# Convolution block and routed experts on one core: warming matmuls and the first transposes, the last chunk's slots, and the paddings of list B in another order

### What is the reference?

```python
x = x + _L0_conv_ref(_ln_c(x), L0_conv_kernel, L0_conv_bias)
t = _to_tokens(x)
t = t + _L0_ffn_ref(_ln_t(t), L0_ffn_router_w, L0_ffn_w_gate, L0_ffn_w_up, L0_ffn_w_down)
x = _from_tokens(t, x)
```

```python
g = jnp.einsum('sd,edh->esh', flat, w_gate)
u = jnp.einsum('sd,edh->esh', flat, w_up)
y = jnp.einsum('esh,ehd->esd', jax.nn.silu(g) * u, w_down)
out = jnp.einsum('esd,se->sd', y, dense_w)
```

### What does the change do?

TensorE: the opening has eleven `keep_warm` matmuls in one row and no further ones between the centrings of experts 0 and 1 and the first transposes. Two `keep_warm` in place of four stand ahead of the first unit. `rank(LAST)` stands ahead of `down(0)` and `transpose_z(3)`. ScalarE: `router_blocks` stands ahead of `pad_both(0)`, and `weight_heads(0)` behind it. VectorE: `slots(LAST)` and `write_weights(LAST)` stand ahead of `add_rows(0)` and `z_tails(3)`; in step 4 `add_rows(2)` stands behind `z_tails(5)`. SP: the paddings of list B stand behind the loads of units 7 to 15, with those of units 16 to 18 behind them.

```diff
-            load_set(U1, U1 + 4, zsa, ROW_A, tab2, 2 * TILES)
+            load_set(U1, U2 - 3, zsa, ROW_A, tab2, 2 * TILES)
             for e in range(1, E):
                 sp.dma_start(zsb[bass.ds(ends_at[E + e], P), :], nulls[:]).then_inc(b_padded, 16)
-            load_set(U1 + 4, U2, zsa, ROW_A, tab2, 2 * TILES + 8)
+            load_set(U2 - 3, U2, zsa, ROW_A, tab2, 2 * TILES + 2 * (U2 - 3 - U1))
...
             pe.wait_ge(ident_ready, 1)
-            keep_warm(ps_y1, 5)
+            keep_warm(ps_y1, 11)
             centre_router()
             centre(0)
             centre(1)
-            keep_warm(ps_y1, 4)
             transpose_x(0)
...
             transpose_z(0)
-            keep_warm(ps_y0, 4)
+            keep_warm(ps_y0, 2)
...
                     gate_up(u, 0, at[u])
+                if u == 2:
+                    rank(LAST)
                 if u == UNITS - 1:
...
                     transpose_z(u + 1)
-                if u == 2:
-                    rank(LAST)
...
             normalise_x(0)
-            weight_heads(0)
+            router_blocks()
             act.wait_ge(pads_zeroed, 2)
             pad_both(0)
-            router_blocks()
+            weight_heads(0)
             weight_heads(1)
...
             gated(1)
+            slots(LAST)
+            write_weights(LAST)
             for u in range(2, UNITS + 2):
                 if u == TABLE_UNIT + 1:
                     full_row()
-                add_rows(u - 2)
+                if u != TABLE_UNIT:
+                    add_rows(u - 2)
                 if u + 1 < UNITS:
                     z_tails(u + 1)
-                if u == 2:
-                    slots(LAST)
-                    write_weights(LAST)
+                if u == TABLE_UNIT:
+                    add_rows(u - 2)
                 if u < UNITS:
                     gated(u)
```

### What did one profiled run look like?

How to read it: one execution, slowest core, us unless ns; L and a number is a source line. 1 busy time by engine, 2 the same in 40 slices (tenths; PEclk the granted TensorE clock), 3 DMA queues, 4 the chain that set the end, 5 groups by cost and what they waited for, 6 DMA issues and landing times.

```text
span 208.0 us, 4522 instructions
## 1 busy us (share of the span) xinstructions
PE 188.4 (91%) x1184; PEld 162.6 (78%) x1184; DVE 120.9 (58%) x484; ACT 112.8 (54%) x251; POOL 125.8 (60%) x143
## 2 busy tenths in 40 slices
PE   5999999999999999979998999999999999998400
PEld 4677699989988877869877998999898889997300
DVE  5255778657568877875654555655655555654300
ACT  2378476457543136646655666666665666665100
POOL 6504055786577577477657577633577777776710
PEclk9999999999999999999999999999999999999965
DMA  5999900101011155335696345652333654621100
GB/s 175 341 393 387 310 2 2 53 30 53 28 46 38 40 139 127 96 118 158 199 228 182 101 129 155 193 162 82 78 95 94 174 153 132 171 88 48 50 15 0
DMA packets 22407, 26.34 MB, mean 127 GB/s; under 512 B 4192, under 2 KB 16996, under 8 KB 22384
## 3 DMA queue, kind: packets, MB, share of 16 engines
q1 hardware_dynamic: 18032, 17.46, 29.3%
q0 software_dynamic: 4064, 8.60, 12.1%
q10 hardware_dynamic: 288, 0.01, 0.1%
HBM read 15.84 MB, written 11.41 MB: 131 GB/s over the span
## 4 chain that ended last, share of the span: by engine, by line
PE 74%; DMA 6%; POOL 6%; issue 4%; SPq 3%; DVE 2%; POOLq 1%; ACT 0%; ACTq 0%
PE ps_gu L347 20%; PE ps_y L451 12%; PE ps_gu L433 7%; PE ps_gu L428 7%; PE ps_gu L423 7%; PE ps_h L441 6%; PE ps_z L412 3%; DMA zsb<-zt 3%; PE ps_gu L326 3%; POOL out L1046 2%; PE ps_gu L364 2%; POOL zsa L1024 2%; DMA rwt<-router 2%; PE ps_y L377 2%; PE ps_h L377 2%
## 5 line engine op out<-in xcount | busy, mean ns | idle before, releaser
L1033 POOL DMA_INDIRECT zsb<-zt x38 | 37.0, 973 | 21.0 <-issue 9.0
L1046 POOL DMA_INDIRECT out<-zt x38 | 36.9, 972 | 13.9 <-issue 10.4
L599 ACT ACTIVATE sg<-ps_gu,zt 128x256 f32<-128x256 f32 x76 | 36.1, 475 | 16.5 <-PE ps_gu L433 12.6
L347 PE MATMUL ps_gu<-pad,ckw 128*128 128x256 f32 x192 | 44.1, 382 | 0.2 <-ACT rwp L586 0.2
L451 PEld LDWEIGHTS ps_y<-wall,hT 128*128 128x128 f32 x304 | 39.5, 191 | 5.3 <-issue 2.4
L896 DVE TENSOR_TENSOR hh<-ps_gu,sg 128x512 f32<-128x512 f32 x38 | 26.3, 691 | 28.4 <-ACT sg L599 28.4
L451 PE MATMUL ps_y<-wall,hT 128*128 x304 | 40.3, 275 | 1.5 <-ACT hT L606 1.5
L1024 POOL DMA_INDIRECT zsa<-zr x32 | 31.8, 993 | 16.3 <-DVE zr L785 9.6
L347 PEld LDWEIGHTS ps_gu<-pad,ckw 128*128 128x128 f32 x192 | 35.5, 188 | 6.7 <-issue 1.9
L423 PE MATMUL ps_gu<-wall,z_hi 128*128 x76 | 33.5, 441 | 0.0
L904 DVE SCALAR_TENSOR_TENSOR zt<-ps_y,zt 128x128 f32<-128x128 f32 x76 | 23.1, 346 | 16.9 <-PE ps_y L451 16.9
(11 more groups left out here) (150 smaller groups left out, 218.3 us busy)
## 6 DMA issues: line engine op xcount, KB each, us to landing
zt<-zsb SPq DMA_DIRECT2D x38, 131.0 KB, 2.2
zt<-zsa SPq DMA_DIRECT2D x38, 67.0 KB, 2.3
xt<-x_rows SPq DMA_DIRECT2D x8, 256.0 KB, 7.3
ew<-gate_up_w SPq DMA_DIRECT2D x8, 256.0 KB, 6.8
xp<-x_pairs SPq DMA_DIRECT2D x8, 256.0 KB, 8.2
zsb<-nulls SPq DMA_DIRECT2D x8, 131.0 KB, 4.1
wall<-down_w SPq DMA_DIRECT2D x1, 1024.0 KB, 11.8
ckw<-conv_k SPq DMA_DIRECT2D x2, 384.0 KB, 6.4
```

The costliest lines, as they stand in the source:

```text
L347: last = nc.tensor.matmul(dst, ckw[:, h * BANDS + k, :], pad[n % 2][:, h * IMG:(h + 1) * IMG, below:below + PAIRS, dx:dx + WW], start=k == ...
L599: nc.scalar.activation(sg[u % 2][:, s, :], ps_gu[u % 2][:, s * N:s * N + H], ACT.Silu, scale=zt[:, u % RING, s, RSTD:RSTD + 1]).then_inc(s ...
L1033: nc.gpsimd.indirect_dma_start(zsb, bass.IndirectOffsetOnAxis(row[:, SLOT_B:SLOT_B + 1].bitcast(U32), 0), row, None, bounds_check=last_row ...
L1046: nc.gpsimd.indirect_dma_start(out, bass.IndirectOffsetOnAxis(row[:, TOKEN:TOKEN + 1].bitcast(U32), 0), row[:, ACC:ACC + P], None, bounds_ ...
```

### How fast was the old version?

| what | us |
|---|---|
| median of 3 runs (lowest, highest) | 208.78 (207.47, 210.5) |
| the profiled execution, its own time | 209.74 |
| span of the profiled execution, first to last instruction | 208.0 |
| outside the span | 1.74 |
| busy in the span: TensorE | 188.4 (91%) |
| busy in the span: GpSimd, VectorE, ScalarE | 125.8, 120.9, 112.8 |

### What was expected?

TensorE was taken as the bound, with gains only where it waits or runs slowly. Opening 1.0, step 4 0.5, paddings 1.4 and unit 28 0.2 sum to 3.1 us, taking the median from 208.78 to 205.7 (8 of 10 in 204.4 to 207.9).

### What happened to the run time?

Run time went down by 1.3%.

| | before | after |
|---|---|---|
| median of 4 runs (lowest, highest), us | 208.89 (207.47, 210.5) | 206.18 (205.88, 206.57) |
| ratio of the medians, 95% interval | | 0.9866 [0.9824, 0.9907] |
| profiled execution, us | 209.74 | 205.88 |
| its span, us | 208.0 | 204.1 |

The change takes 2.7 us off the median. The forecast was 3.1 and a time of 205.7 (204.4 to 207.9). The profiled executions differ by 3.9 us. Both numbers are right and say different things: the profile of before lay above its median and that of after was the fastest of its four runs. The same changed kernel, run again beside the last experiments, had a median of 207.07 against 209.77 (ratio 0.9878 [0.9842, 0.9914]) and a profiled execution of 207.78, 1.9 us longer than this one. So a term of a few tenths, read from one profile against another, must show in several of them before it counts.

What follows compares the result with a forecast made beforehand.

Steps and rivals of the forecast that it cites:

- The stretches that give nothing: 23 to 70 and 112 to 160 us: TensorE always busy, gaining nothing and passing earlier gains or losses on.
- Opening: Up to the first convolution: unbroken warming raises the clock earlier, router blocks no longer last; gain 1.0 us, bounds 0.2 and 1.2.
- clock rises no earlier: Rival in the opening: centrings stay at the low level, opening gives only 0.3; 206.4 us, chance 0.24.
- the clock falls in the new idle time: Rival: TensorE's 0.8 us stand before xn drops the clock, convolution runs at half rate; 209.9 us, chance 0.05.
- Warming ahead of unit 0: Before the first gate_up: two warming matmuls fewer, covered by VectorE's low part; gain 0, bounds -0.1 and 0.2.
- Slots: Last chunk's slots moved ahead: scatter 1.2 us earlier, but unit 7's load waits for the table; sum 0, bounds -0.1 and 0.4.
- Step 4: Ahead of the second table: unit 5's low part before two sums starts table passes earlier; gain 0.5 us, bounds 0 and 0.5.
- Paddings and unit 11: Paddings issued later remove unit 11's wait for its load; gain 1.4 us, bounds 0.9 and 1.5, nothing lost at unit 16.
- the paddings only move the stall: Rival at unit 16: late load costs TensorE up to 1.4, unit 28 set back 0.2; 207.0 us, chance 0.17.
- GpSimd's units 9 to 11: List A sendings: with the paddings moved, these units land late instead of units 4 to 6.
- Unit 28: Wait for a load behind GpSimd's last list A sendings goes; gain 0.2 us, bounds 0 and 0.4.
- The sum: Whole kernel: 1.0 + 0 + 0 + 0.5 + 1.4 + 0.2 = 3.1 us gained, median 205.7; forecast's chance 0.50.

Runs made afterwards that it cites:

- e2: Changed kernel with the paddings of list B put back between units 10 and 11; 206.93 us, ratio 0.9916 to the kernel before.
- e3: Changed kernel with the last chunk's rank put back behind transpose_z(3) and its slots behind step 2's sums and low part; 208.22 us, ratio 0.9965 to the kernel before.
- e4: Changed kernel with the sums add_rows(2) put back ahead of the low part of unit 5 in step 4; 206.82 us, ratio 0.9895 to the kernel before.
- e6: Changed kernel with five warming matmuls at the start, then a pause, and none behind the centrings; 207.54 us, ratio 0.9875 to the kernel before.
- e10: Changed kernel with list B's seven paddings spread, one behind the loads of each of units 12 to 18; 206.23 us, ratio 0.9838 to the kernel before.
- e12: Changed kernel with GpSimd's last two reports moved, so it no longer waits for the unit just sent to land; 206.58 us, ratio 0.9855 to the kernel before.
- e15: Changed kernel run again unaltered, beside the third group; 207.07 us, ratio 0.9878 to the kernel before.
- e9: Changed kernel with VectorE's shift of the first chunk moved ahead of the second load's statistics; 206.24 us, ratio 0.9817 to the kernel before.
- e5: Changed kernel with ScalarE's old opening order, router blocks behind the weight copies and pad; 207.6 us, ratio 0.9894 to the kernel before.
- e14: Kernel before with only the last chunk's rank, slots and weights moved ahead; 208.11 us, ratio 0.9931 to the kernel before.
- e1: Changed kernel with the old warming: five matmuls, a pause, and four behind the centrings; ScalarE's new order stays; 206.93 us, ratio 0.9909 to the kernel before.
- e13: Changed kernel with the edits of e9, e10 and e12 together; 204.78 us, ratio 0.9777 to the kernel before.

### Why was the prediction right, and where it was not?

**The stretches that give nothing.** Right: 23 to 70 us is as full as it was, and the 57.68 us from the first convolution to the first table pass a gain ahead of them on unchanged.

**Opening, 1.0 (0.2 to 1.2).** It was 1.41 in the profile. The mechanism held: the higher level came earlier, the convolution stands behind VectorE's `pad` and not behind the router blocks. The step that failed is "the upper bound is xn at 10.18 plus nothing else late". I took `xn` as fixed by the kernel, but it follows a load. VectorE's statistics started at 7.46 before and at 7.04 after, and this 0.42 is the whole of the excess over 1.0 in this one pair of profiles. In eight profiles (the changed kernel's, e2, e3, e4, e6, e10, e12 and e15) the convolution starts 4.36 to 4.38 us behind those statistics, and they start anywhere from 6.68 to 7.95. So the new bound of the opening is the second load of x, with a spread of over a microsecond that no order on TensorE can touch. e9 took it away.

Two smaller terms were off as well. The row of 22 passes took 5.06 us and not 4.70 here, and 4.34 in e15, where the higher level came inside the row. And the router blocks, counted in the 1.0, are worth 0.08 (e5).

*The rival "clock rises no earlier"* fell in the form in which it gave 206.4: in all ten profiles with the unbroken row the higher level was there at the centrings, at the latest within their first pass (2.21 us for the four in e5, 1.96 in the others). Nor does the pause fix the moment of the rise: with it, the passes get faster at about 11.2 (before), within the centrings (e6) and not before 11.5 (e14, whose transposes still take 0.94). The Trainium skill, "TensorE: Matmul & The Clock Gate", section "Part 1: The HAM clock gate (the "warmup" mystery)", says that the moment varies from run to run of one kernel. The trace agrees: behind the same row the router's four passes took 0.77 us in the changed kernel, 0.51 in the same kernel again (e15) and 0.86 in e5, where they take 0.99 all at the lower level. What stays open is how much of the median's gain is the longer row: in e6's profile taking the four trailing matmuls away did as much alone, and its ratio, 0.9875, is e15's 0.9878.

*The rival "the clock falls in the new idle time"* fell: TensorE stood 0.67 us in the changed kernel, 1.95 in e15 and 1.69 in e4, and the transposes behind it took 0.65 to 0.66 each time.

**Warming ahead of unit 0, 0.** Right: the first `gate_up` starts 1.07 us behind the transposes of unit 0 in both kernels, and a wait of 0.20 for `z_hi` took the place of the two matmuls. No run undoes this part alone.

**Slots, 0 (-0.1 to 0.4). This is the step that failed.** I followed the last scatter to SP's load of unit 7, saw that the load waits for the table too, and called the gain zero because "VectorE's work up to that copy has the same length in the new order". Three things were missing. First, order matters and not only length: TensorE reaches unit 6 0.36 us earlier in e14 than before, and 0.38 earlier in the changed kernel than in e3, though only 0.22 earlier by the mean of the ten. I had priced exactly this wait ("TensorE then stood 0.4 us for the slots ahead of `down(1)`, and that wait is gone") and set it off against a cost of the low part that did not come. Second, the paddings of list A take their addresses from these slots. They are in no row that I read, and once the table is early they land last: 0.74 us at units 7 and 8 (e3). Before, SP waited last for the table there (0.7 us by its waits), which covered this: two covers lay over one stall. Third, the chain of the kernel before runs from these slots on to unit 11, and I followed it no further than unit 7. The slots release the last chunk's scatters at 85.29, GpSimd sends units 0 to 2 behind them, and the chain goes on:

```profile
96.78 2.97 DMA zsb<-zt
...
101.65 0.36 SPq L301
...
106.63 3.19 DMA zt<-zsa
```

That is unit 2 landing, which lets SP load unit 10, then the seven paddings, then unit 11's load, for which TensorE stood. In e14 the paddings go out 86.67 us behind the convolution and not 88.83, 2.16 earlier; their issues took 1.9 longer in that execution, and 0.48 of the stall went. By the ratios the slots were worth 1.4 alone (e14) and 1.8 to 2.1 inside the change (e3's 0.9965 against 0.9866 and 0.9878); e3's profile accounts for 1.62 from the convolution to unit 37.

**Step 4, 0.5 (0 to 0.5).** 0.66 by e4 against the changed kernel's profile, 0.50 against the mean of the ten. Right in its place; the wait ahead of the table shrank by 0.56 there.

**Paddings and unit 11, 1.4 (0.9 to 1.5), nothing given back.** The stall was 1.46 (e2) and 1.53 (profile). Their moment was forecast as 112.4 in times that leave out the opening's gain; in such times it was 112.12 + 1.41 = 113.5, 1.1 late. GpSimd was as forecast: unit 15's loads went out at 110.10 + 1.41 = 111.5, where unit 7 was to be stored at 111.4. But these two loads took SP 1.84 us. Unit 16's load was in time in the changed kernel's two profiles. But something was given back at another place than I had looked: 3.35 against 2.93, 0.42 us, at unit 15, and from nothing (e1: 20.70) up to 0.9 (e15: 21.59 against 20.69) in units 12 to 19. *The rival "the paddings only move the stall"* came to pass in e6, with 1.3 to 1.5 us at unit 16 where I had written up to 1.4: "at worst 1.4 of the gain comes back there" was the right bound, and the value in it depends on how long the paddings' issues take (3.5 to 4.9 us in the late place) and how late the loads land behind them. e10 and e13, with the paddings spread, show little of either loss. What makes TensorE's weight load stand under "issue" while the seven paddings are in flight was not tested; only that it goes with them in most profiles is shown: from unit 14 to 15 it is 3.01 to 3.45 us in eight of the nine with the late row, and 2.93 to 2.96 in e1 and in all profiles without it.

By the forecast GpSimd's units 9 to 11 would land late. Unit 9 did: sent at 112.51, it held GpSimd until 117.70. But that is no proof of the paddings' part, since in the kernel before unit 8, sent at 114.01, held it until 119.28, when no padding had been issued for nearly 9 us.

**Unit 28, 0.2 (0 to 0.4).** 0.24 in the profile, which was luck: what is lost here goes from 0 to 0.99 over the executions with the change. It goes, in the main, with GpSimd's first output, 13.1 to 14.9 us behind unit 19 where nothing is lost (e12, e13, the changed kernel, e2) and 16.98 to 17.24 where 0.67 to 0.99 are; e3, e6 and e10 don't fit the order. As I read it, whatever TensorE gains ahead of that, GpSimd must gain too, or it is paid back here. That is where e9's 0.93 went in its profile, and e15, with 0.72 lost here and 0.52 at the paddings, shows how the same kernel's executions come to differ by more than the 1.2 us between the profile's gain and the median's. e12, which moves that output forward, has no wait left; but neither has the changed kernel's first profile, so e12 fits the reading and does not prove it.

**The sum.** 3.1 forecast, 2.7 in the median, 3.8 accounted for in the profile. The good total is partly errors that cancel: too low for the slots and the opening of this one execution, too high for what the paddings and the end of list A gave back.

### What carries over to other kernels?

When several waits are removed at once, ask of each transfer on the new path what else it waits for, and follow every output of a moved step, its paddings and addresses too: the second cover of a stall shows only when the first has gone. Where an engine stands behind data, a gain ahead of it is worth what its supplier gains as well; in e9's profile what TensorE won at the start was lost again at units 28 and 29, where it waits for what GpSimd frees. Bulk transfers that must go out somewhere can be spread one at a time between loads: in the two kernels that do so units 12 to 19 take 20.69 and 20.82 us, against 20.69 before the change, though e10's median alone does not show it. And one profile against one profile reads a term of 0.5 us wrong when the same kernel's profiles differ by 1.9.

### What did the runs show of the hardware?

How long a padding DMA takes to land is not set by its place alone. The page gives the median from issue to landing of the eight DMAs from `nulls` to `zsb`, in the kernel before and in the changed one:

```profile
zsb<-nulls SPq DMA_DIRECT2D x8, 131.0 KB, 4.1
...
zsb<-nulls SPq DMA_DIRECT2D x8, 131.0 KB, 7.3
```

With the same late row it was 7.1 to 7.4 in six of nine profiles, 6.5 in e1 and 3.4 in e4 and e5; spread out it was 7.1 in e10 and 2.7 in e13. What decides between the two was not found.

GpSimd's waits for its own sendings to land are 1.69 us before and 1.61 in the changed kernel behind the paddings. The Trainium skill, "DMA: Bandwidth & Descriptors", section "Queues, rings and completion order", says that a semaphore's increment lands only behind all earlier writes of the same DMA engine. These two waits fit it, and the trace does not single it out as the cause. In the kernel before a wait of the same size stands where SP was issuing loads and no paddings:

```profile
119.28 0.97 POOL L1033 DMA_INDIRECT zsb<-zt  x1 [1.74 <-DMA zsb<-zt]
```

The start of VectorE's statistics, which wait for the second load of x, varied by 1.27 us between executions (6.68 to 7.95) with nothing changed in the loads. I had not expected TensorE to lose time under "issue", 0.45 and 0.60 us at one weight load, during transfers that it does not wait for.
